# Attention on one core: another order of segments, masked copies, row-maxima transposes and evacuations within a head

**Trace summary.** The page is one execution under the profiler, slowest core; times in us unless marked ns, Lnnn a source line. Parts: engine busy times, 40 slices in busy tenths (PEclk is TensorE's granted clock), DMA queues, the critical chain, the costliest instruction groups (busy, mean ns, idle before and its releaser), DMA issues.

```text
span 1417.6 us, 29140 instructions
## 1 busy us (share of the span) xinstructions
PE 1302.6 (92%) x10944; PEld 696.4 (49%) x10944; DVE 1004.1 (71%) x2270; ACT 836.7 (59%) x1327; POOL 807.2 (57%) x552
## 2 busy tenths in 40 slices
PE   2999999999999798888899999999999999999998
PEld 1444444444444344555555555555555555555544
DVE  7886688765656777777787777777777778777311
ACT  4555111112222287787888887887887887888710
POOL 0000232332342278777878888888888888888800
PEclk9999999999999999999999999999999999999999
DMA  7565856426446364675642232342452342322051
GB/s 294 211 146 131 230 181 209 145 83 206 156 139 201 78 61 59 80 112 64 108 144 89 89 101 83 104 144 84 127 181 84 116 151 80 91 76 62 26 173 52
DMA packets 149131, 175.45 MB, mean 124 GB/s; under 512 B 46080, under 2 KB 103424, under 8 KB 148992
## 3 DMA queue, kind: packets, MB, share of 16 engines
q1 hardware_dynamic: 131584, 156.81, 41.5%
q10 hardware_dynamic: 17408, 16.78, 3.7%
HBM read 113.38 MB, written 59.90 MB: 122 GB/s over the span
## 4 chain that ended last, share of the span: by engine, by line
PE 43%; DVE 27%; ACT 16%; issue 9%; ACTq 3%; DMA 1%; POOL 1%; SPq 0%; POOLq 0%; DVEq 0%
ACT arena L1186 5%; PE bank L1378 5%; PE bank L1363 5%; PE bank L219 5%; PE bank L220 5%; PE bank L221 5%; PE bank L1406 5%; PE bank L1407 4%; ACT arena L1193 4%; DVE arena L860 3%; DVE arena L1276 3%; ACTq L827 3%; DVE arena L1251 3%; DVE arena L1257 2%; PE bank L981 2%
## 5 line engine op out<-in xcount | busy, mean ns | idle before, releaser
L1099 POOL TENSOR_TENSOR arena<-arena 128x768 f16<-128x768 f32 x384 | 624.8, 1645 | 181.7 <-DVE arena L1276 138.6
L1186 ACT ACTIVATE arena<-bank,exp_scale 128x512 f32<-128x512 f32 x448 | 300.1, 681 | 53.7 <-PE bank L1378 45.6
L1248 DVE CUSTOM_DVE_ANT_0 bank<-bank,arena 128x128 f32<-128x128 f32 (+3 forms) x512 | 245.9, 499 | 117.3 <-PE bank L1363 116.3
L1363 PE MATMUL bank<-arena 96*128 96x512 f16 (+3 forms) x768 | 228.5, 329 | 60.8 <-DVE arena L1251 45.0
L1193 ACT ACTIVATE arena<-arena 128x768 f16<-128x768 f32 (+1 forms) x320 | 247.1, 772 | 2.6
L219 PE MATMUL bank<-wslot,xnT_h 128*128 128x512 f16 x640 | 243.7, 381 | 2.0 <-ACT xnT_l L1164 1.2
L221 PE MATMUL bank<-wslot,xnT_l 128*128 128x512 f16 x640 | 242.4, 379 | 0.0
L220 PE MATMUL bank<-wslot,xnT_h 128*128 128x512 f16 x640 | 242.2, 378 | 0.0
L1378 PE MATMUL bank<-arena 98*128 98x128 f16 (+3 forms) x1152 | 220.7, 273 | 4.7 <-ACT arena L1186 4.7
L981 PE MATMUL bank<-xnT_h,arena 128*128 128x512 f16 x512 | 194.2, 379 | 2.5 <-DVE arena L883 2.5
L983 PE MATMUL bank<-xnT_h,arena 128*128 128x512 f16 x512 | 194.2, 379 | 0.0
(11 more groups left out here) (114 smaller groups left out, 1650.0 us busy)
## 6 DMA issues: line engine op xcount, KB each, us to landing
arena<-v_scr SPq DMA_DIRECT2D x64, 130.0 KB, 2.4
arena<-in_L_attn_x SPq DMA_DIRECT2D x16, 512.0 KB, 7.5
q_scr<-arena ACTq DMA_DIRECT2D x64, 128.0 KB
k_scr<-arena ACTq DMA_DIRECT2D x64, 128.0 KB
w_scr<-arena SPq DMA_DIRECT2D x32, 256.0 KB, 2.1
arena<-q_scr SPq DMA_DIRECT2D x64, 128.0 KB, 2.5
arena<-k_scr SPq DMA_DIRECT2D x64, 128.0 KB, 2.5
wslot<-w_scr SPq DMA_DIRECT2D x16, 512.0 KB, 4.5
```

The costliest lines, as they stand in the source:

```text
L1099: nc.gpsimd.tensor_tensor(p_l[:, n % 2, cs], p32[:, cs], p_h[:, n % 2, cs], ALU.subtract).then_inc(s_lop, 1)
L1186: act.activation(p32[:, 512 * u:512 * u + 512], src, ACT.Exp, scale=exp_scale[:]).then_inc(s_exp, 1)
L1248: nc.vector.tensor_tensor_reduce(src, src, later_keys[:, 512 - w:512], 1.0, -3.0e38, ALU.add, ALU.max, dst).then_inc(s_max, 1)
L1363: pe.matmul(acc[:, 0:w], q_st[0:KR, k, t * P:(t + 1) * P], k_st[0:KR, k, k0:k0 + w], start=True, stop=True).then_inc(s_a, 1)
```

**Old kernel.**

- median of 3 runs: 1420.1 us (1418.37 to 1420.14)
- profiled execution: its own time / its span: 1419.45 us / 1417.6 us
- granted TensorE clock, mean: 0.999
- PE busy: 1302.6 us (92%)
- VectorE (DVE) busy: 1004.1 us (71%)
- ScalarE (ACT) busy: 836.7 us (59%)
- GpSimd (POOL) busy: 807.2 us (57%)
- between 700 and 1000 us: PE, DVE, ACT, POOL busy: 278.61, 231.37, 244.50, 244.69 us

**Reference program.**

```python
B, S, D, H, HD = 2, 1024, 1024, 32, 32
xn = layernorm(x)
q, k, v = rotary(xn @ wq), rotary(xn @ wk), xn @ wv      # (b, s, H, HD) each
scores = einsum('bqhd,bkhd->bhqk', q, k) / sqrt(HD)
scores = where(tril, scores, finfo.min)                  # causal
probs = softmax(scores)
out = x + einsum('bhqk,bkhd->bqhd', probs, v).reshape(b, s, d) @ wo + xn @ dequant(W_q, scale, zero).T
```

**Modification.** It changes the order of the work on each engine's program, and no operation is added or dropped. Segments 7 (query tile 3, 512 keys) and 8 (query tile 4, 128 keys) change places, and on TensorE the segments are spread differently behind the units. ScalarE makes the second high part (`high(n, 1)`) ahead of the copy of the transposed row maxima. VectorE takes the maximum of segment 1 ahead of the sums of head n-2, and copies unit 4 with its mask after the low part of the row maxima and ahead of segment 5. TensorE transposes the row maxima after unit 1.

```diff
-SEGMENTS_AFTER_UNIT = [(0,), (1, 2), (3,), (4,), (5, 6), (7,), (8, 9), (10,), (11,)]
+SEGMENTS[7], SEGMENTS[8] = SEGMENTS[8], SEGMENTS[7]
+SEGMENTS_AFTER_UNIT = [(0,), (1,), (2, 3), (4,), (5,), (6, 7), (8,), (9, 10), (11,)]
@@ attn_act
                 exps(n, 2)
+                high(n, 1)
                 if n + 1 < PAIRS:
                     copy_rows(n + 1)
                 exps(n, 3)
-                high(n, 1)
                 exps(n, 4)
@@ attn_dve
                 maxima(0, 1)
                 if n >= 1:
                     high(n - 1)
+                maxima(1, 2)
                 if n >= 2:
                     sum_parts(n - 2)
-                maxima(1, 4)
+                maxima(2, 4)
                 mask(n, 3)
                 maxima(4, 5)
-                mask(n, 4)
-                maxima(5, 6)
                 if n + 1 < PAIRS:
                     rows_low(n + 1)
-                maxima(6, 8)
+                mask(n, 4)
+                maxima(5, 8)
                 if n + AHEAD - 1 < FIRST_T:
                     evacuate(n + AHEAD - 1)
                 maxima(8, NSEG)
@@ attn_pe
-                    if u == 2 and n + 1 < PAIRS:
+                    if u == 1 and n + 1 < PAIRS:
                         transpose_max(n + 1)
```

**After the run.** The edit saved 1.6% of the run time.

The changed kernel takes 1396.5 us (median of 4 runs, 1395.02 to 1397.61) against 1419.2 us before in the same runs: 22.7 us less, a ratio of 0.9835 with a 95% interval of [0.9823, 0.9848]. The forecast was 1392 us (1380 to 1408).

The account below looks back on a forecast made before the run. TensorE was taken to bound the attention stage. A mean gain of 0.5 us over 62 heads made 31 us, less 3 us for new waits; 1420.1 less 28 gave 1392 us, range 1380 to 1408.

Parts of the forecast that it names:

- What bounds the stage: Attention stage, 700 to 1000 us: TensorE bounds it, busy for 278.61 of 300 us; its idle time can be won.
- The main cause: TensorE, segment 3: its wait for the maximum of segment 1, 31.8 us in 45 heads, nearly goes.
- What the wait gives: Segment 3 on TensorE: the maximum of segment 1 comes 0.6 us earlier, and about 0.65 us a head is won.
- What masked copy 4 passes on: VectorE's masked copy of unit 4 ends 0.45 to 0.5 us earlier; heads waiting for ScalarE's transposed-group copy gain 0.45 us.
- the size of the gain in the other half: Heads not held by a transposed group's copy: gain 0.5 to 0.65 us, as ScalarE's 0.88 us idle takes the second high part.
- its mean: Mean gain of 0.5 us over the 62 heads that compute segments for a later one: 31 us.
- the way to a slower kernel: Segment 4, exponentials 3 and 4 wait for later maxima and masks: 0.8 us against 0.7 won, 1426 us; slower 0.08.
- the allowance of 3 us for new waits: Whole kernel: 3 us taken off the 31 us gain for waits between engines that now stand closer.

**Why the prediction was nearly right, and where it was too high.**

**What bounds the stage: right.** TensorE was taken as the engine whose idle time decides. It was busy for 278.61 of 300 us in the middle of the stage and is busy for 287.13 now, at the same granted clock of 1.00, while no engine's work changed by over 1%.

**The main cause: right.** The forecast put the gain down to one wait: segment 3's scores on TensorE waited for the maximum of segment 1, which VectorE took only behind the sums of an older head. That wait fell from 31.8 us in 45 heads to 5.8 us in 11. The move of this one maximum ahead of the sums, made alone in the kernel before, gave 1395.9 us (ratio 0.9826 [0.9812, 0.9841]), as much as the whole change with 1396.5 us (0.9835 [0.9823, 0.9848]). The changed kernel with the sums back in front took 1415.8 us: 5 us of the gain are left without this order, nearly all in the heads with a group's high part. This order is the cause of most of the measured gain.

**What the wait gives: slightly too high.** The forecast had 0.65 us a head. By the idle times in the timelines the wait went from 0.56 us to nothing in three heads of four and from 1.16 to 0.52 in the fourth, 0.58 us on the mean. One of the three and the fourth in the kernel before, then the fourth in the changed kernel:

```profile
883.39 0.39 PE L1363 MATMUL bank<-arena 96*128 96x512 f16 x1 [0.56 <-DVE arena L1251]
...
909.34 0.39 PE L1363 MATMUL bank<-arena 96*128 96x512 f16 x1 [1.16 <-DVE arena L1251]
```
```profile
898.92 0.39 PE L1364 MATMUL bank<-arena 96*128 96x512 f16 x1 [0.52 <-DVE arena L1252]
```

The fourth is the head in which GpSimd makes a group's low part while VectorE casts, and the cast takes twice as long there. The mean of the waits hid that.

**What masked copy 4 passes on: the path right, the size right in one of two kinds of head.** The copy was to end 0.45 to 0.5 us earlier, and half of the heads, those whose product with v waits for ScalarE's copy of a transposed group, were to gain 0.45 us. Counted from the cast the masked copy starts 0.60 us earlier in a head without the slow cast, and these heads gained 0.46 us, those with the slow cast only 0.29. That the chain runs through exponential 4 and the group's copy was shown by putting the 1.00 us copy ahead of exponential 4: 1378.0 us, with 0.63 us less in just those heads. The Trainium skill says in "PSUM — Partial Sum Buffer", section "Engine vs sequencer instructions", that the queues of ScalarE, VectorE and GpSimd are strict FIFO. The trace agrees: the copy starts at 916.05, behind exponential 4 (915.42), in the changed kernel, and ahead of it (893.15, then 894.05) with the two exchanged.

**The step that failed: the size of the gain in the other half, 0.5 to 0.65 us, with only 3 us in all for new waits.** The head with a group's high part gained 0.61 us, the plain one only 0.31. TensorE's recorded idle time fell from 0.90 to 0.34 us in the first and from 0.56 to 0.34 in the second. The first lost a wait of 0.34 us more, that of unit 7 for ScalarE's exponential, which the forecast had not listed. Both got new waits. The reordering put two segments behind unit 5, and the second of them needs the maximum of segment 5, which now comes after the row maxima's low part and the masked copy. In TensorE's timeline of the changed kernel, a plain head:

```profile
874.66 0.39 PE L1379 MATMUL bank<-arena 98*128 98x128 f16 x4
875.00 0.23 PE L1364 MATMUL bank<-arena 96*128 96x128 f16 x1
...
876.92 0.33 PE L1364 MATMUL bank<-arena 96*128 96x384 f16 x1
877.59 0.23 PE L1364 MATMUL bank<-arena 96*128 96x128 f16 x1 [0.34 <-DVE arena L1249]
```

That wait is 0.34 us in half of the heads, or 0.17 us a head and 10.5 us over 62. Putting the masked copy and that maximum back in their old place halved it, to 0.15 us, and gave 1391.8 us (0.9795). Segment 4, at 875.00, comes 0.34 us behind the start of unit 3; in the kernel before it was 0.23 us:

```profile
884.37 0.39 PE L1378 MATMUL bank<-arena 98*128 98x128 f16 x4
884.60 0.22 PE L1363 MATMUL bank<-arena 96*128 96x128 f16 x1
```

The 0.11 us is its wait for the maximum of segment 2, the first of the two in this line of VectorE in the changed kernel:

```profile
874.26 1.28 DVE L1252 TENSOR_REDUCE arena<-bank 128x1 f32<-128x512 f32 x2
```

A wait this short has no bracket in the timeline. The forecast had named such waits as the way to a slower kernel, with 0.8 us a head, because maxima 2 and 3 and both masked copies would come later behind the moved sums. That premise was wrong: in both kernels the cast, the sums and the maximum of segment 1 stand ahead of the maximum of segment 2, in one order or the other, and it ends 2.6 us after the cast's start in both. It is TensorE that comes sooner to segment 4, 2.68 us after the cast's start instead of 3.30.

**Not seen: the early heads.** All the rows behind the forecast were from 700 us on, and its mean was taken for all 62 heads. In 13 heads ahead of them, whose projection piece makes a part of v (up to about 695 us), a head gained only 0.28 us, against 0.41 over the 47 heads behind them. They are bound in part by a chain that the forecast did not have: ScalarE's copy of the piece of v, VectorE's evacuation, and a maximum that segment 10 needs.

**Not seen: the parts of the change cancel.** ScalarE's new order was taken only as filling idle time, and the rest had only the allowance of 3 us for new waits. With ScalarE's order put back the changed kernel took 1408.6 us (0.9918), 12 us more. Its trace has 5.7 us of that from about 695 us on, 4.0 us in the heads that make v, up to about 681 us, and 1.9 us in the head between, where the granted clock was 0.57 for 4 us; an estimated 1.5 us of the last are the clock's and not the order's, as a like head before it lost 0.35 us. So without it, the rest of VectorE's and TensorE's reordering costs about 13 us beyond the moved maximum alone. That the forecast came within 5 us is in part luck: these two effects, neither of which had a term of its own, have nearly the same size.

**What to carry to other kernels.**

With two banks in turn and fixed orders on each engine, look for the operation that stands between a producer's bank and its release without being needed there. Moving that one line alone was worth 1.7% here, as much as the whole rearrangement. Then read the next wait by kind of head, not as a mean: the heads with a transposed group were held by one 1.00 us copy behind an exponential, and its place was worth another 1.3%. Read the waits in each stretch of the stage, too: the early heads, whose projection piece makes v, had another chain here and gained less. Do not pull a wait apart without asking what stands behind the consumer: moving segment 7 (the second of the two behind unit 5) behind the next unit starved VectorE for 0.53 us and cost 13 us.

**What the runs showed of the hardware.**

A cast on VectorE takes 0.75 us in most heads and longer in the head in which GpSimd works on a group: 1.35 us in the kernel before and 1.50 us in the changed one. GpSimd's and VectorE's timelines of the changed kernel:

```profile
895.53 2.12 POOL L1116 TENSOR_TENSOR arena<-arena 128x1024 f16<-128x1024 f32 x1
```
```profile
896.76 1.50 DVE L1277 CAST arena<-arena 128x1152 f16<-128x1152 f32 x1
```

GpSimd's operation ends at 897.65, and the cast, recorded from 896.76, ends at 898.26, 0.61 us later. In the kernel before, the cast of such a head ended 0.62 us behind GpSimd's operation (908.01 against 905.26 and 2.13 us). The other kernels vary the moment at which the two meet: the cast began 1.51 us after GpSimd's operation with ScalarE's order put back and took 1.24 us; it began 1.06 us after it with the masked copy put back and took 1.69 us; and in the last such case of the kernel before it began 0.57 us after it and took 2.18 us. In all of these it ended 0.61 to 0.62 us behind GpSimd's operation, which took 2.12 to 2.14 us each time. So nearly the whole cast was done after GpSimd had finished, and not both at half speed. No run took GpSimd's operation away. The Trainium skill states in "SBUF — State Buffer", section "Who interferes with whom", that a cast on VectorE in a two-port mode and a GpSimd operation take a shared port pair for a whole instruction and the other one is blocked; the traces agree with that.
